# Three slot tiles per five projections, and the first maxima beside the last six tiles

### What does this kernel compute?

```python
x = L0_attn_x                                   # 2 x 2048 x 256
xn = _layernorm(x, axis=-1)
# attention branch, on xn
h = layernorm(xn) * ln_scale + ln_bias
c_q, c_kv = h @ w_down_q.T, h @ w_down_kv.T     # latent 128
q, k, v = c_q @ w_up_q.T, c_kv @ w_up_k.T, c_kv @ w_up_v.T
q, k = rope(q), rope(k)
attn = softmax(q @ k.T / 8)                     # per head, 2048 x 2048
attn_out = (attn @ v) @ w_out.T + xn
# expert branch, on xn
top2, index = top_k(xn @ router_w, 2); weight = softmax(top2)
expert = (silu(xn @ gate[e]) * (xn @ up[e])) @ w_down[e]
return x + attn_out + sum of weight * expert over the two chosen
```

### What was edited?

- In the mixed steps three tiles go with five projections (tile, none, tile, none, tile) instead of two with three. The last four projections take two tiles, and the last six tiles run in steps without a projection.
- The first group's maxima leave the loop of the third stage. They are made in those last steps, two products for each, and reduced head by head (512 columns at a time) in the three banks of the projections. The constants of the third stage (mask, ones, identity, scales) get places of their own in memory and are set there too.
- In the first stage the first normalisation moves from VectorE to ScalarE, the loads are reordered, and 13 matmuls without a use stand among TensorE's instructions there.
- At the end 22 such matmuls stand ahead of the last output products, and the last 512 rows of output are added and stored in two halves. A one-column Exp stands ahead of the first group's exponentials.

```diff
...
+    BUSY = [1, 0, 4, 3, 2, 2, 1]
...
-            sp.dma_start(scale_sb[:, :], ln_scale).then_inc(ident_in, 16)
-            sp.dma_start(bias_sb[:, :], ln_bias).then_inc(ident_in, 16)
             load(1)
-            sp.dma_start(router_sb[:, :, :], router.rearrange("(k p) e -> p k e", p=P)).then_inc(weights_in, 16)
-            sp.dma_start(iota_sb[:, :], iota).then_inc(weights_in, 16)
             load(2)
+            sp.dma_start(router_sb[:, :, :], router.rearrange("(k p) e -> p k e", p=P)).then_inc(router_in, 16)
+            sp.dma_start(iota_sb[:, :], iota).then_inc(router_in, 16)
+            load(3)
+            sp.dma_start(scale_sb[:, :], ln_scale).then_inc(scales_in, 16)
+            sp.dma_start(bias_sb[:, :], ln_bias).then_inc(scales_in, 16)
+            sp.dma_start(earlier_sb[:, :], earlier).then_inc(weights_in, 16)
+            load(4)
             sp.dma_start(wdq_sb[:, :, :], wdq.rearrange("(k p) c -> p k c", p=P)).then_inc(weights_in, 16)
             sp.dma_start(wdkv_sb[:, :, :], wdkv.rearrange("(k p) c -> p k c", p=P)).then_inc(weights_in, 16)
+            load(5)
             sp.dma_start(wuv_sb[:, :], wuv).then_inc(weights_in, 16)
-            sp.dma_start(earlier_sb[:, :], earlier).then_inc(weights_in, 16)
-            for n in range(3, CHUNKS):
+            for n in range(6, CHUNKS):
                 load(n)
             sp.dma_start(qk_first[:, :, :], w_qk[0]).then_inc(ahead_in, 16)
...
@@ -259,13 +295,11 @@
                 dve.wait_ge(norm1, CT * (n + 1))
                 statistics(n, xn_all[:, tiles(n), :], moments2, var_eps2, small2)

-            def normalise1(n):
+            def shift(n):

                 dve.wait_ge(rstd1_set, n + 1)
-                for j in range(CT):
-                    t = CT * n + j
-                    nc.vector.tensor_scalar(xn_all[:, t, :], xn_all[:, t, :], moments1[:, t, 0:1], rstd1[:, t:t + 1],
-                                            ALU.subtract, ALU.mult).then_inc(norm1, 1)
+                nc.vector.scalar_tensor_tensor(shift1[:, tiles(n)], moments1[:, tiles(n), 0], -1.0, rstd1[:, tiles(n)], ALU.mult, ALU.mult
+                                               ).then_inc(shift1_set, 1)

...
+            def normalise1(n):
+
+                act.wait_ge(shift1_set, n + 1)
+                for t in range(CT * n, CT * (n + 1)):
+                    nc.scalar.activation(xn_all[:, t, :], xn_all[:, t, :], ACT.Identity, bias=shift1[:, t:t + 1], scale=rstd1[:, t:t + 1]
+                                         ).then_inc(norm1, 1)
...
+            nc.scalar.activation(ratio[:, 0:1], zeros[:, 0:1], ACT.Identity)
             for n in range(CHUNKS):
+                normalise1(n)
+                if n > 0:
+                    turn_out(n - 1)
                 clear(2 * n)
                 clear(2 * n + 1)
-                turn_out(n)
+            turn_out(CHUNKS - 1)
...
+            def keep_busy(count):
+
+                for _ in range(count):
+                    nc.tensor.matmul(v_bank[0][:, :], ident[:, :], xn_all[:, 0:2, :].rearrange("p t d -> p (t d)"), start=True, stop=True)
...
+                if n < len(BUSY):
+                    keep_busy(BUSY[n])
             router_logits(CHUNKS - 1)
+            pe.wait_ge(weights_in, 16 * 4)
...
-    assert 2 * (STEPS - FIRST - DRAIN) == 3 * SLOT_TILES
+    MIXED = STEPS - FIRST - DRAIN
+    ALONE = SLOT_TILES - MIXED * 3 // 5 - DRAIN // 2
...
             if s < FIRST:
                 return None
-            if s >= STEPS - DRAIN:
-                return SLOT_TILES + s - (STEPS - DRAIN) if s < STEPS else None
-            k, r = divmod(s - FIRST, 3)
-            return (2 * k, None, 2 * k + 1)[r]
+            if s >= STEPS:
+                return SLOT_TILES - ALONE + s - STEPS
+            k, r = divmod(s - FIRST, 5)
+            if s >= FIRST + MIXED:
+                return (3 * k, None, 3 * k + 1, None)[r]
+            return (3 * k, None, 3 * k + 1, None, 3 * k + 2)[r]

         def each(step):

-            for s in range(STEPS + 1):
+            for s in range(STEPS + ALONE + 4):
                 step(s, tile_of(s))
+
+        def first_maxima(s, part):
+
+            at = 2 * (s - STEPS - 1) + part
+            return (at,) if 0 <= at < KT else ()
...
+                if s == STEPS + 3:
+                    sp.wait_ge(done.mask_clear, 1)
+                    sp.sem_inc(done.passed, 1)
+                    sp.dma_start(constants.ident[:, :], identity).then_inc(done.consts_in, 16)
+                    for u in range(2):
+                        sp.dma_start(constants.mask_sb[DH * u:DH * u + CT, :, :], row_mask.rearrange("m (t q) -> m t q", q=P)
+                                     ).then_inc(done.consts_in, 16)
...
+            def first_products(s, part):
+
+                for n in first_maxima(s, part):
+                    if n == 0:
+                        pe.wait_ge(lo_done, STEPS)
+                        pe.wait_ge(q_early, 16 * len(QUARTERS))
+                        pe.wait_ge(k_early, 16 * len(QUARTERS))
+                    need(pe, done.first_max, 2 * n - 1)
+                    q, keys = P * (n // 4), CH * (n % 4)
+                    for u in range(2):
+                        head = slice(DH * u, DH * (u + 1))
+                        mm = nc.tensor.matmul(pr_bank[(2 * n + u) % BANKS][:, :], q_first[head, 0, q:q + P],
+                                              k_first[head, 0, keys:keys + CH], start=True, stop=True)
+                    mm.then_inc(done.a_done, 1)
...
+                first_products(s, 0)
...
+                first_products(s, 1)
...
+            def first_reduced(s, part):
+
+                for n in first_maxima(s, part):
+                    dve.wait_ge(done.a_done, n + 1)
+                    for u in range(2):
+                        nc.vector.tensor_reduce(maxes[:, u, n // 4, n % 4:n % 4 + 1], pr_bank[(2 * n + u) % BANKS][:, :], AX.X, ALU.max
+                                                ).then_inc(done.first_max, 1)
...
+                first_reduced(s, 0)
...
+                first_reduced(s, 1)
+                if s == STEPS + 1:
+                    nc.vector.memset(constants.neg_max[:, :, :], 0.0).then_inc(done.blank_set, 1)
+                    nc.vector.memset(constants.ones_sum[:, :], 1.0).then_inc(done.blank_set, 1)
+                    nc.vector.tensor_scalar(constants.keep_scale[:, :], rstd1[:, :], 1.0, None, ALU.add).then_inc(done.keep_set, 1)
+                    nc.vector.scalar_tensor_tensor(constants.keep_shift[:, :], moments1[:, :, 0], -1.0, rstd1[:, :], ALU.mult, ALU.mult
+                                                   ).then_inc(done.keep_set, 1)
...
+            pool.wait_ge(lo_done, STEPS)
+            nc.gpsimd.memset(constants.mask_sb[:, :, :], 0.0).then_inc(done.mask_clear, 1)
+            nc.gpsimd.memset(constants.ones_row[:, :].bitcast(F32), 1.0).then_inc(done.consts_set, 1)
...
-            sp.dma_start(ident[:, :], identity).then_inc(consts_in, 16)
-            sp.wait_ge(mask_clear, 1)
-            sp.sem_inc(passed4, 1)
-            for u in range(2):
-                sp.dma_start(mask_sb[DH * u:DH * u + CT, :, :], row_mask.rearrange("m (t q) -> m t q", q=P)).then_inc(consts_in, 16)
...
+                if n == B * QC - 1:
+                    tiles = slice(CT * n + CT // 2, CT * (n + 1))
+                    sp.wait_ge(acc_half, 1)
+                    sp.dma_start(out_t[:, CT * n:CT * n + CT // 2, :], acc[:, CT * n:CT * n + CT // 2, :]).then_inc(out_done, 16)
                 sp.wait_ge(acc_done3, last + 1)
                 sp.wait_ge(mixed, CHOICES * CT * (n + 1))
                 sp.dma_start(out_t[:, tiles, :], acc[:, tiles, :]).then_inc(out_done, 16)
-            sp.wait_ge(out_done, 16 * B * QC)
+            sp.wait_ge(out_done, 16 * (B * QC + 1))
...
-                if isinstance(i, int) and i == 0 and c == 0 and s == 0:
-                    pe.wait_ge(done.lo_done, PAIRS * 8 - 2)
-                    pe.wait_ge(done.xt_set, SLOT_TILES)
-                if isinstance(i, int) and i == 0 and c == 0 and s == 1:
-                    pe.wait_ge(done.lo_done, PAIRS * 8)
...
+                ends = isinstance(g, int) and g == GROUPS
+                if ends:
+                    pe.wait_ge(max_done, KT * GROUPS)
+                    for u in range(22):
+                        head = slice(DH * (u % 2), DH * (u % 2 + 1))
+                        nc.tensor.matmul(a_bank[0][:, u % 2, :], q_hl[QC - 1][head, 0, 0:P], k_hl[1][head, 0, 0:CH], start=True, stop=True)
                 pe.wait_ge(norm_done, g)
                 for t in range(CT):
+                    if ends and t == CT // 2:
+                        mm.then_inc(op_half, 1)
                     for u in range(2):
                         q = P * t + DH * u
...
-                    if within(g + 1, GROUPS) and s < KT - 1:
+                    if within(g, GROUPS - 1) and s < KT - 1:
                         maxima(i, c, s)
...
```

(94 more changed lines are left out.)

### What did one profiled run look like?

The page is one execution under the profiler, slowest core; times in us unless marked ns, Lnnn a source line. Parts: engine busy times, 40 slices in busy tenths (PEclk is TensorE's granted clock), DMA queues, the critical chain, the costliest instruction groups (busy, mean ns, idle before and its releaser), DMA issues.

```text
span 2873.0 us, 51332 instructions
## 1 busy us (share of the span) xinstructions
PE 2807.6 (98%) x17542; PEld 1577.9 (55%) x17542; DVE 2309.9 (80%) x2616; ACT 1467.3 (51%) x1844; POOL 2404.5 (84%) x1197
## 2 busy tenths in 40 slices
PE   6999999899999999999999999999999999999998
PEld 6445555455555555555555555555555555555554
DVE  7567887878888888888888888888888888888885
ACT  1577888564444444444444444444444444444443
POOL 2754444389999999999999999999999999999996
PEclk9999999899999999999999999999999999999999
DMA  9788777712111112121211121112111212121100
GB/s 366 280 286 272 249 253 250 240 40 48 36 46 38 47 38 50 35 48 37 50 36 48 37 50 36 47 37 50 36 48 37 50 36 48 37 50 35 49 12 25
DMA packets 132935, 252.22 MB, mean 88 GB/s; under 512 B 17178, under 2 KB 71322, under 8 KB 126755
## 3 DMA queue, kind: packets, MB, share of 16 engines
q1 hardware_dynamic: 123682, 218.67, 24.7%
q0 software_dynamic: 6144, 16.79, 1.9%
q10 hardware_dynamic: 2816, 13.11, 1.3%
HBM read 131.05 MB, written 117.44 MB: 86 GB/s over the span
## 4 chain that ended last, share of the span: by engine, by line
PE 92%; DVE 3%; ACT 2%; issue 2%; DMA 1%; POOL 0%; SPq 0%; ACTq 0%; DVEq 0%; POOLq 0%
PE s_bank L1059 30%; PE s_bank L1040 25%; PE a_bank L1024 8%; PE s_bank L1046 8%; PE s_bank L1097 4%; PE s_bank L716 4%; PE a_bank L701 3%; PE s_bank L546 2%; PE s_bank L1071 2%; PE s_bank L732 2%; PE s_bank L526 1%; DVE maxes L1163 1%; DMA y_rows<-work 1%; ACT probs L1135 1%; ACT acc L1141 1%
## 5 line engine op out<-in xcount | busy, mean ns | idle before, releaser
L1299 POOL TENSOR_TENSOR sums<-sums,probs 128x1024 f32<-128x1024 f32 x699 | 1773.6, 2537 | 67.4 <-POOL sums L1299 1.3
L1163 DVE TENSOR_REDUCE maxes<-a_bank 128x2 f32<-128x1024 f32 x1024 | 1203.2, 1226 | 131.0 <-PE a_bank L1024 130.8
L1135 ACT ACTIVATE probs<-s_bank 128x1024 f32<-128x1024 f32 x1024 | 1050.5, 1027 | 198.2 <-PE s_bank L1046 91.9
L1059 PE MATMUL s_bank<-probs,v_sb 128*64 128x512 f32 x4096 | 925.1, 594 | 0.2 <-ACT probs L1135 0.2
L1059 PEld LDWEIGHTS s_bank<-probs,v_sb 128*64 128x64 f32 x4096 | 286.3, 137 | 508.9 <-issue 478.4
L1145 ACT ACTIVATE o_raw<-s_bank 128x512 f32<-128x512 f32 x64 | 38.3, 599 | 1000.5 <-PE s_bank L1059 1000.5
L1046 PE MATMUL s_bank<-row_max,ones_row 64*128 64x512 f32 x2048 | 405.7, 390 | 0.0
L1040 PE MATMUL s_bank<-q_hl,k_first 64*128 64x512 f32 x2304 | 336.9, 396 | 1.5 <-ACT o_raw L1145 1.4
L1040 PE MATMUL s_bank<-q_hl,k_second 64*128 64x512 f32 x2304 | 336.0, 396 | 1.9 <-ACT probs L1135 1.8
L835 POOL TENSOR_TENSOR by_sin<-turned,sin_sb 128x512 f32<-128x512 f32 x124 | 158.2, 1276 | 210.3 <-ACT turned L767 201.0
L1040 PEld LDWEIGHTS s_bank<-q_hl,k_second 64*128 64x128 f32 x2304 | 192.6, 184 | 86.7 <-ACT probs L1135 64.1
(11 more groups left out here) (128 smaller groups left out, 2944.1 us busy)
## 6 DMA issues: line engine op xcount, KB each, us to landing
qk_scratch<-hi SPq DMA_DIRECT2D x128, 256.0 KB, 2.2
qk_scratch<-lo SPq DMA_DIRECT2D x128, 256.0 KB, 2.3
q_hl<-qk_scratch SPq DMA_DIRECT2D x192, 128.0 KB, 2.7
v_scratch<-v_half SPq DMA_DIRECT2D x16, 1024.0 KB, 4.8
v_sb<-v_scratch SPq DMA_DIRECT2D x64, 256.0 KB, 11.3
k_second<-qk_scratch SPq DMA_DIRECT2D x32, 512.0 KB, 8.9
k_first<-qk_scratch SPq DMA_DIRECT2D x28, 512.0 KB, 8.5
slot_rows<-zeros ACTq DMA_DIRECT2D x16, 640.0 KB, 11.5
```

What stands on the lines that cost most here:

```text
L1059: mm = nc.tensor.matmul(own(c, 0)[DH * u:DH * (u + 1), 0, :], v_sb[w][:, u, s, :], probs[:, 2 * s + u, :], start=(s == 0), stop=(s == KT - 1))
L1135: nc.scalar.activation(probs[:, 2 * s:2 * s + 2, :], own(c, s)[:, :, :], ACT.Exp, scale=SCALE).then_inc(exp_done, 1)
L1163: nc.vector.tensor_reduce(maxes[:, :, s // 4, s % 4:s % 4 + 1], a_bank[s % 2][:, :, :], AX.X, ALU.max).then_inc(max_done, 1)
L1299: nc.gpsimd.tensor_tensor(total[:, :, :], probs[:, 0:2, :] if n == 1 else total[:, :, :], term, ALU.add).then_inc(add_done, 1)
```

### How long did it take before?

| | before |
|---|---|
| time, median of 3 runs | 2875.47 us |
| time of the profiled execution | 2874.82 us |
| its span in the trace | 2873.0 us |
| TensorE busy | 2807.6 us (98%) |
| VectorE busy | 2309.9 us (80%) |
| ScalarE busy | 1467.3 us (51%) |
| GpSimd busy | 2404.5 us (84%) |
| chain that ended last | TensorE 92%, VectorE 3%, ScalarE 2%, issue 2%, DMA 1% |

### Did it help?

The kernel now needs 1.7% more time.

The kernel after the change takes 2925.38 us (median of 4 runs, 2922.54 to 2928.41) beside 2876.2 us for the kernel before; the ratio is 1.0169 with a 95% interval of 1.0151 to 1.0186. Slower, and outside the predicted range of 2858 to 2879 us.

What follows compares the result with a forecast made beforehand. The prediction took TensorE to set the pace in the stage of projections and expert tiles. A gross gain of 13.5 us, less 7 and 3, plus 3, left 6.5 us: 2869 us, range 2858 to 2879.

Steps and rivals of the forecast that it cites:

- a gain of 6.5 us: Whole kernel: 13.5 us gross, less 7 of bank stalls and 3 of query loads, plus 3 from start, table load and output.
- TensorE paces the mixed steps: Stage of projections and expert tiles: TensorE works back to back, busy 99.69 of 100 us; moving tiles inside gains nothing.
- Eight tiles fewer in the loop: Loop of projections and tiles: eight tiles of 3.02 us leave it, so it ends 24.2 us earlier.
- Projections wait until VectorE has emptied their PSUM bank: Mixed steps: bank back after 5.87 us, wanted after 5.60; some 0.3 us stall per cycle, 24 times, 7 us.
- The loads of the queries come into view: After the last tile's store: q_hl loads, formerly 5.56 us under the maxima, show for some 3 us.
- The last steps, with maxima beside tiles: After the last projections: eight steps, each four reductions of 512 beside a tile, 3.7 us each; whole closing stretch 44 us.
- Start, table load and tail: Normalising on ScalarE with TensorE fillers at the start, early table load, output in halves: together 3 us gained.
- The way to the other side that it named: ScalarE and VectorE queues delay banks, 1 us lost per cycle, 24 in all; 8 us of q loads show: 2891 us.

### Why was the prediction wrong?

**The cause of the loss was not among its terms.** The forecast was a gain of 6.5 us, summed over the stages that the change rewrites; attention, whose loop the change leaves as it is, had no term and so stood at nothing. That step failed, for it was attention that lost, 10.1 us at each of the five turns of its loop: the change adds 34 instructions to ScalarE ahead of the attention loop, and that shift alone, made in the old kernel with waits that are already met, takes it from 2877.26 to 2924.77 us (ratio 1.0164, beside 1.0169 for the whole change). Moved on by another 222 or 94 instructions, to 256 or 128 behind the old place, the changed kernel takes 2878.61 and 2874.32 us, as before the change (ratios 1.0001 and 0.9997).

**How it works, as the traces show it.** At each of five turns of the loop ScalarE needs code again. It arrives in blocks. At one turn of the changed kernel ScalarE ran two control instructions 3.1 us after the branch, and then nothing for 7.85 us, until the second block was there. That block comes late because the loads of the next keys and values start at that very moment: they begin 0.2 us after the last copy of the old turn, and their queue filled the DMA engines until shortly before ScalarE went on (its packets took 103.6% of the engines' time from 1440 to 1444 us). With those loads begun 25.7 us after the copy and nothing else altered, the 7.85 us fell to 2.06, the whole pause from 10.65 to 4.77, and the time to 2894.52 us: 31 of the 49 us came back. That the code's packets wait in line behind those of the loads is the likely way; no run looked at the queue itself.

What the shift decides is how much ScalarE can do until the second block comes. With the loop at its old place the first block holds enough, and ScalarE went on after 2.4 to 3.0 us without a second pause. Shifted by 17 instructions it holds four exponentials, and at one turn ScalarE paused 3.1 us after them (2893.24 us for the kernel). Shifted by 34 it holds the two control instructions and no exponential, and ScalarE pauses 9.5 to 11.0 us.

The Trainium skill, page "Runtime: NRT & Kernel Launch", section "Instruction fetch mechanics", says that a taken branch whose target is outside the small window of code an engine holds forces a fetch before execution goes on. The traces agree: instruction packets stand at every turn, and the pauses end when they have come (the last packet before the exponentials had landed at 1443.40, and ScalarE went on at 1444.83). That page of the Trainium skill puts a block at 16 KiB or 256 instructions. Here the packets of the queue in question hold 8192 bytes, one starts within 0.7 us of ScalarE's passing each further 128 instructions of the loop, and a shift by 128 gives the short pause again, so for ScalarE in this case the measurement decides for 128.

**What a turn costs.** 10.1 us more (297.5 beside 287.4 us). About 8 are the longer pause (10.65 beside 2.42 us). The remaining 2 fit what followed, though no run separated them: TensorE idled 8.3 us and then ran six products in 1.65 us instead of 0.85, at the lower of its two clocks; from 1446 to 1450 us it was busy throughout at a granted clock of 0.50, which makes two us of work out of four.

**The terms that it did have, one by one.** They add up to nothing that could be measured instead of 6.5 us, as the changed kernel shows with its loop moved back to a good place (ratios 1.0001 and 0.9997).

- TensorE paces the mixed steps: nearly held. It was busy 98.69 us of the 100 from 300 to 400 and 97.09 of the next 100, beside 99.69 and 99.97 before.
- Eight tiles fewer in the loop, put at 24.2 us less the 7 of stalls, 17.2 in all: too much. From the start of the first projection to the start of projection 124 it took 348.87 us instead of 360.12, 11.3 us less. TensorE's busy time there fell by 20.6 us (351.79 to 331.18) and its idle time grew by 9.4.
- Projections wait until VectorE has emptied their PSUM bank, put at 7 us: right mechanism, too small. From the list of TensorE's waits between 175 and 560 us after the change (total us, times, longest), the first line is that wait, which was 1.8 us in 5 waits before:

```profile
PE a_bank L785 <- DVE lo L918: 11.0, 26, 1.1
PE a_bank L1121 <- DMA q_hl<-qk_scratch: 4.8, 1, 4.8
```

- The loads of the queries come into view, put at 3 us: the second line, 4.8 us.
- The last steps, with maxima beside tiles, put at 3.7 us each: 4.7. TensorE's timeline after the change, at the product that opens each step's reductions:

```profile
521.88 0.50 PE L768 MATMUL a_bank<-k_first,q_first 64*128 64x512 f32 x2 [0.42 <-DVE maxes L888]
...
526.59 0.50 PE L768 MATMUL a_bank<-k_first,q_first 64*128 64x512 f32 x2 [0.42 <-DVE maxes L888]
...
531.30 0.50 PE L768 MATMUL a_bank<-k_first,q_first 64*128 64x512 f32 x2 [0.42 <-DVE maxes L888]
```

  A pair of reductions of 512 takes 1.28 to 1.29 us, 0.64 each, not the 0.57 taken as half of a reduction of 1024; and in a step VectorE also waits 0.68 us for TensorE's products and 0.80 us for ScalarE's part of the expert's gate. From the start of projection 124 (502.74 us) to the end of the maxima (551.88, where the negation begins) it took 49.1 us, not 44.
- Start, table load and tail, put at 3 us together: the start alone gave more. The first projection begins at 153.87 us instead of 162.20, 8.3 us earlier. From the end of the last normalisation product on VectorE to the end of the span it took 5.4 us (2920.7 - 2915.28) instead of 6.6 (2873.0 - 2866.39). The load of ScalarE's table, 1.28 us just ahead of the first exponential before, now ends at 553.45, while the queries are still awaited.

In sum the maxima end 3.9 us earlier (551.9 instead of 555.8): the 8.3 us of the start less some 4 that the rearranged stage itself lost. The wait for queries takes that back, and the first scores stand at 558.06 us instead of 557.36.

**The way to the other side that it named** (banks that come back later, for 24 us of stalls, and 8 us of loads of queries, giving 2891 us) had the right sign for the wrong reason. The stalls were 11 us in all and the loads 4.8.

### What carries over to other kernels?

A change of code ahead of a rolled loop moves that loop in the engine's instruction stream, and the loop can lose time at every turn without one of its instructions being altered. Look in the trace for "issue" idle of one engine that repeats with the loop's period, and test it with a few dozen idle instructions ahead of the loop before you judge the change itself: here 94 of them took the changed kernel from 2925.38 to 2874.32 us. And keep large loads away from the moment at which a loop turns back: here that gave 31 of the 49 us, and the move of the loop all of them.

### What was not expected of the hardware?

- Code arrived late behind data: the same pause was 10.65 us with the loads of keys and values starting at the turn and 4.77 us with those loads moved away. What remained were two waits for code, one after the other, of 2.97 and 2.06 us.
- The place counts by 128 instructions on ScalarE: with the loop shifted by 128 or 256 the pause was 2.4 to 3.0 us as at its old place, shifted by 34 it was 9.5 to 11.0, shifted by 17 split in two.
